# Dealing the TensorE work of one pipeline step anew over its eight slots, with the value products in two pairs

### What does this kernel compute?

```python
def _L0_attn_a_ref(x, ...):                     # HEAD = 16, HD = 8
    kv = _ln(x, kvn_w, kvn_b) @ kv_w + kv_b
    q = (_ln(x, qn_w, qn_b) @ q_w + q_b)
    ...
    qn = _ln(_rotary(q, x, rh_w, rh_b), ln_w, ln_b)
    kn = _ln(_rotary(k, x, rh_w, rh_b), ln_w, ln_b)
    scores = jnp.einsum('bhqd,bhkd->bhqk', qn, kn) / np.sqrt(HD)
    attn = jax.nn.softmax(scores, axis=-1)
    a = jnp.einsum('bhqk,bhkd->bhqd', attn, v)
    a = a.transpose(0, 2, 1, 3).reshape(b, c, dims)
    return a @ out_w + out_b

x = x + _L0_attn_a_ref(_layernorm(x), ...)
x = x + _L0_ffn_ref(_layernorm(x), ...)         # sigmoid(xr W_r) * (relu(xk W_k)^2 W_v)
```

### Which lines change?

On TensorE `pv(2)` and `pv(3)` of a batch run next to each other in slot 0 of the following step, `pv(0)` and `pv(1)` in slot 4. The second half of the q and k projection goes from slot 0 to slot 7 of the step before, `max_t` from slot 0 to slot 2, `fz_t` from slot 3 to slot 2, `on_t` and `z_t` from slot 4 to slot 5, `out_proj` from slot 5 to slot 6. `centre` waits for the sine product only before its second matmul. ScalarE's work follows, and its feed-forward step is split: the ReLU in slot 5, the tanh in slot 6.

```diff
--- before.py
+++ after.py
@@ -419,11 +419,13 @@
 
         def centre(b):
             wait(pe, "cosed", b)
-            wait(pe, "sined", b)
+            if b < 2:
+                wait(pe, "sined", b)
             wait(pe, "square", b - 1)
             wait(pe, "centred", b - 1)
             wait(pe, "gv", b - 7)
             nc.tensor.matmul(psA[:], centre_w[:, 0, :], YC[:], start=True, stop=False)
+            wait(pe, "sined", b)
             nc.tensor.matmul(psA[:], centre_w[:, 1, :], YS[:], start=False, stop=True).then_inc(S["c_ps"], 1)
 
         def var(b):
@@ -504,46 +506,42 @@
             for p in range(NP):
                 if on(c - 2):
                     scores(c - 2, p)
-                    if c == 3 and p > 0:
+                    if c == 3 and p > 2:
                         wait(pe, "mT", 0)
                     keep_busy({2: 1, 3: 1}.get(c, 0), psV[:, 0:T])
                 if on(c - 4):
                     shifted(c - 4, p)
                 if p == 0:
-                    if on(c):
-                        proj_q(c, 1)
                     if on(c - 5):
+                        pv(c - 5, 2)
                         pv(c - 5, 3)
-                    if on(c - 3):
-                        max_t(c - 3)
                 if p == 1:
                     if on(c):
                         centre(c)
                 if p == 2:
                     if on(c - 5):
                         out_t(c - 5)
-                    if on(c - 4):
-                        pv(c - 4, 0)
-                if p == 3:
+                    if on(c - 3):
+                        max_t(c - 3)
                     if on(c - 6):
                         fz_t(c - 6)
+                if p == 3:
                     if on(c):
                         var(c)
                 if p == 4:
                     if on(c - 4):
+                        pv(c - 4, 0)
                         pv(c - 4, 1)
+                if p == 5:
                     if on(c - 5):
                         on_t(c - 5)
                     if on(c + 1):
                         z_t(c + 1)
-                if p == 5:
                     if on(c - 6):
                         ffn_kr(c - 6)
+                if p == 6:
                     if on(c - 5):
                         out_proj(c - 5)
-                if p == 6:
-                    if on(c - 4):
-                        pv(c - 4, 2)
                     if on(c):
                         hr_t(c)
                 if p == 7:
@@ -552,6 +550,7 @@
                     if on(c + 1):
                         proj_v(c + 1)
                         proj_q(c + 1, 0)
+                        proj_q(c + 1, 1)
                 yield c, p
 
         def opening():
@@ -583,10 +582,12 @@
             proj_v(2)
             keep_busy(1)
             proj_q(2, 0)
+            proj_q(2, 1)
 
         opening()
         def closing():
 
+            pv(B - 1, 2)
             pv(B - 1, 3)
             yield B + 4, 0
             fz_t(B - 2)
@@ -698,10 +699,12 @@
             nc.scalar.activation(FC[:, part, :], fz_bank(b), ACT.Copy, scale=vecs[:, 4 + part:5 + part]).then_inc(S["fzT"], 1)
             nc.scalar.activation(FP[:, part, 1:T], fz_bank(b)[:, 0:T - 1], ACT.Copy, scale=past[:, part:part + 1]).then_inc(S["fzT"], 1)
 
-        def ffn_kr(b):
+        def ffn_k(b):
             wait(act, "kr_ps", b)
             wait(act, "kact", b - 1)
             nc.scalar.activation(KR[:], psA[:, 0:T], ACT.Relu).then_inc(S["krelu"], 1)
+
+        def ffn_r(b):
             wait(act, "gv", b - 1)
             nc.scalar.activation(TH[:], psA[:, T:2 * T], ACT.Tanh, scale=0.5).then_inc(S["th"], 1)
 
@@ -712,11 +715,12 @@
                 if p == 1:
                     if on(c - 5):
                         ot(c - 5, 1)
-                    if on(c - 3):
-                        max_parts(c - 3)
                     if on(c):
                         centred(c)
                         squared(c)
+                if p == 2:
+                    if on(c - 3):
+                        max_parts(c - 3)
                 if p == 3:
                     if 0 <= c - 6 < B - 4:
                         fz_t(c - 6, 1)
@@ -724,16 +728,18 @@
                 if p == 4:
                     if on(c - 4):
                         ot(c - 4, 0)
+                if p == 5:
                     if on(c - 5):
                         on_t(c - 5)
                     if on(c + 1):
                         z_t(c + 1)
-                if p == 5:
+                    if on(c - 6):
+                        ffn_k(c - 6)
                     if on(c):
                         spread(c)
                 if p == 6:
                     if on(c - 6):
-                        ffn_kr(c - 6)
+                        ffn_r(c - 6)
                 if p == 7:
                     if on(c):
                         qk_parts(c)
@@ -777,11 +783,13 @@
 
             ot(B - 1, 1)
             yield B + 4, 0
-            ffn_kr(B - 2)
+            ffn_k(B - 2)
+            ffn_r(B - 2)
             on_t(B - 1)
             yield B + 4, 1
             yield B + 4, 2
-            ffn_kr(B - 1)
+            ffn_k(B - 1)
+            ffn_r(B - 1)
             yield B + 4, 3
             yield B + 4, 4
 
```

### What did one profiled run look like?

How to read it: one execution, slowest core, us unless ns; L and a number is a source line. 1 busy time by engine, 2 the same in 40 slices (tenths; PEclk the granted TensorE clock), 3 DMA queues, 4 the chain that set the end, 5 groups by cost and what they waited for, 6 DMA issues and landing times.

```text
span 1345.7 us, 32479 instructions
## 1 busy us (share of the span) xinstructions
PE 1286.9 (96%) x10587; PEld 845.7 (63%) x10587; DVE 1092.2 (81%) x2310; ACT 869.7 (65%) x2184; POOL 505.5 (38%) x816
## 2 busy tenths in 40 slices
PE   6989999999999999988999999999999998999996
PEld 5545555555555555544666666666666665888885
DVE  4789999999999999865878787888788875787875
ACT  2268888888888888875565566556655653656563
POOL 4546666666676766532111111111111100333332
PEclk9999999999999999999999999999999999999998
DMA  2322222222233332210100010000000001233331
GB/s 61 100 77 76 80 79 76 80 83 81 85 93 105 105 81 83 72 35 17 36 25 30 28 51 29 29 29 25 29 29 29 17 17 37 83 86 88 87 88 31
DMA packets 102107, 79.67 MB, mean 59 GB/s; under 512 B 13797, under 2 KB 95270, under 8 KB 101942
## 3 DMA queue, kind: packets, MB, share of 16 engines
q1 hardware_dynamic: 100964, 77.05, 20.0%
q10 hardware_dynamic: 978, 0.54, 0.1%
HBM read 49.76 MB, written 27.79 MB: 58 GB/s over the span
## 4 chain that ended last, share of the span: by engine, by line
PE 49%; issue 1%; DVE 1%; ACT 1%; POOL 0%; POOLq 0%; DVEq 0%; ACTq 0%
PE b_psZ L1447 4%; PE b_psD L1368 4%; PE b_psZ L1379 4%; PE b_g L1431 4%; PE d_psH L1978 4%; PE b_g L1418 4%; PE d_psO L1987 4%; PE b_psM L1480 2%; PE b_psR L1424 2%; PE b_psL L1409 2%; PE b_psR L1440 2%; PE b_psD L1470 2%; PE b_psM L1492 1%; PE d_psV L2019 1%; PE b_psM L1500 1%
## 5 line engine op out<-in xcount | busy, mean ns | idle before, releaser
L827 DVE TENSOR_REDUCE a_MX<-a_psS 128x4 f32<-128x1024 f32 x248 | 302.9, 1221 | 38.6 <-PE a_psS L322 37.1
L630 ACT ACTIVATE a_PT<-a_psE 128x1024 f32<-128x1024 f32 x252 | 260.0, 1032 | 85.0 <-PE a_psE L339 84.8
L1844 POOL TENSOR_TENSOR b_SWB<-b_b2col,b_SW 128x128 f32<-128x128 f32 x65 | 38.8, 597 | 356.1 <-ACT b_SW L1563 356.1
L355 PE MATMUL a_psV<-a_PT,a_VX 128*32 128x256 f32 x2048 | 137.1, 385 | 0.0
L1582 ACT ACTIVATE b_TH<-b_psZ 128x512 f32<-128x512 f32 x65 | 38.9, 598 | 128.1 <-PE b_psZ L1379 124.4
L322 PE MATMUL a_psS<-a_KS,a_QS 48*128 48x256 f16 x992 | 97.6, 275 | 9.4 <-DVE a_MX L827 8.5
L339 PE MATMUL a_psE<-a_QS,a_KS 50*128 50x256 bf16 x1008 | 97.4, 271 | 2.6 <-ACT a_PT L630 2.4
L1602 ACT ACTIVATE b_PR<-b_psL,b_mx 128x128 f32<-128x128 f32 x260 | 93.1, 368 | 1.0
L355 PEld LDWEIGHTS a_psV<-a_PT,a_VX 128*32 128x32 f32 x2048 | 53.4, 109 | 50.8 <-issue 28.5
L1730 DVE SCALAR_TENSOR_TENSOR b_HH<-b_TH,b_psZ 128x512 f32<-128x512 f32 x65 | 44.8, 689 | 44.1 <-ACT b_TH L1582 44.0
L1447 PEld LDWEIGHTS b_psZ<-b_HT,b_w_t 128*128 128x128 f32 x520 | 63.0, 191 | 23.7 <-ACT b_HT L1594 23.7
(11 more groups left out here) (305 smaller groups left out, 3349.5 us busy)
## 6 DMA issues: line engine op xcount, KB each, us to landing
a_KS<-kparts SPq DMA_DIRECT2D x63, 192.0 KB
a_QS<-qparts SPq DMA_DIRECT2D x126, 96.0 KB
qparts<-a_QP SPq DMA_DIRECT2D x64, 96.0 KB, 2.2
a_X<-x_in SPq DMA_DIRECT2D x32, 128.0 KB, 2.3
kparts<-a_KP SPq DMA_DIRECT2D x64, 64.0 KB, 2.1
x<-a_X SPq DMA_DIRECT2D x32, 128.0 KB, 1.8
b_X<-x SPq DMA_DIRECT2D x32, 128.0 KB, 2.1
zT<-b_XT SPq DMA_DIRECT2D x32, 128.0 KB, 2.1
```

Source lines behind the costliest of these rows:

```text
L355: mm = nc.tensor.matmul(psV[32 * h:32 * h + 32, 0:T], VX[:, b % UV, kt, at:at + 32], PT[:, gg, kt, h, :], start=(gg == 0 and kt == 0), sto ...
L630: nc.scalar.activation(PT[:, g % 2, :, h:h + 2, :].rearrange("q k s t -> q s k t"), shifted_banks(b, p), ACT.Exp).then_inc(S["exp"], 1)
L827: nc.vector.reduce_max(MX[:, b % 2, :].rearrange("q (s n) -> q s n", s=2)[:, :, 2 * p:2 * p + 2], score_banks(b, p)[:], AX.X).then_inc(S[" ...
```

### How long did it take before?

| | |
|---|---|
| time, median of 3 runs | 1348.31 us (1348.09 to 1348.59) |
| the profiled execution | 1347.45 us, span 1345.7 us |
| PE busy | 1286.9 us (96%), 10587 matmul records |
| DVE busy | 1092.2 us (81%) |
| ACT busy | 869.7 us (65%) |
| POOL busy | 505.5 us (38%) |
| granted TensorE clock, mean | 0.991 |

### What was predicted before the run?

Each slot was taken as bound by TensorE's work or the loop of scores, maximum and next scores (1.81 us). About 0.7 us saved against idle and exponential waits gave +0.15 us a step, about +4 on 1348: 1352 us, between 1336 and 1361.

### What happened to the run time?

The edit cost 0.52% of the run time.

The changed kernel takes 1354.11 us, median of 4 runs (1353.88 to 1357.64); the kernel before, timed beside it, 1348.2 us (1346.58 to 1348.59). The ratio is 1.0052, with a 95% interval of 1.0037 to 1.0068: slower by half a per cent. The profiled execution has a span of 1352.4 us against 1345.7.

The account below looks back on a forecast made before the run.

Parts of the forecast that it names:

- TensorE's own work would shrink by about half a microsecond a step: TensorE over a full step: five borders removed, which with a vanished wait of 0.17 us saves about 0.7 us a step.
- Five fewer borders between groups of different shape: TensorE, value products no longer beside full-size products: five borders a step removed, each costing about 0.1 us.
- The wait that would vanish: TensorE's wait for the squared ReLU, which now comes earlier: 0.17 us, counted in the 0.7 us a step saved.
- the short slots would give it back: Slots 2, 3 and 6, left with less work than 1.81 us: idle 0.16 + 0.44 + 0.16, nearly 0.8 us.
- the loop of scores and maximum: First phase, scores to maximum to next scores: can set a slot's length, shortest turn 1.81 us, seen in slot 3.
- the exponentials would wait for the pair: Slots 0 and 4: exponentials wait for their slot's first value product, delaying the next shifted product 0.05 to 0.1 us, twice.
- the net: Full step: savings less what is given back, +0.15 us a step, times some 30 steps, about +4 us on 1348.

### Why was the prediction right about the time and wrong about the place?

The change put the four value products of a batch into two pairs and dealt TensorE's other work to the other slots. **The loss of 5.9 us arises in the last four of 34 steps, in which no new batch enters; the full steps last 17.59 us before and 17.58 us after.** With the old order put back in those four steps alone the kernel took 1350.0 us instead of 1354.1, beside 1348.85 for the kernel before, and at the same mean clock of 0.990 the two could not be told apart. The forecast of +4 us was a loss in every full step; that the total came out within 2 us of it is luck.

**That TensorE's own work would shrink by about half a microsecond a step was right in size, but by other parts than named, so the agreement is partly chance.** Five fewer borders between groups of different shape, at 0.1 us each, were to make it. With the row maximum and the exponential both cut to half of the keys, so that neither holds TensorE, the step took 17.09 us in the old order and 16.61 us in the new, 0.48 us less with the same matmuls. It is made of two pairs of value products at 1.87 us where two single ones took 2.00 (the prediction had 1.95 against twice 1.07, which is the length of a record and not the distance to the next start), and of the two halves of a projection that now stand side by side, 0.96 us against 0.53 + 0.63. With scores and shifted products counted as one form, the rows of a step change form 20 times before and 18 times after, so five was a miscount: four changes go with the value products, but `max_t` now stands between two full-size groups and adds two. What costs is the end of a group: a value product took 1.00 us also where the next group, `max_t`, had its own form, 128*32. The Trainium skill's page "TensorEngine Tiling (Array Packing)", section "Key Properties", says that a change of the tiling mode drains TensorE. The 0.13 us at the end of a group of value products fits a drain, but the trace shows it ahead of a group of the same form too, so here it can't be put down to the change of mode alone.

**The wait that would vanish was sized too small.** The prediction took the 0.17 us that one row of the kernel before shows in front of the last product of the feed-forward layer (its squared ReLU comes from GpSimd). The next step's row shows 0.27, and the two values take turns through the full steps:

```profile
368.40 0.71 PE L500 MATMUL a_psA<-a_wv_t,a_KA 128*128 128x128 f32 x4 [0.27 <-POOL a_KA L1139]
```

The slot with it lasted 2.38 us, and 2.06 us with maximum and exponential halved: 0.32 us, of which some is hidden under the modelled end of the record ahead. In the same comparison the old step held 17.59 - 17.09 = 0.50 us of waits in all. With TensorE's own work at 16.61 us a step in the new order, there was 0.98 us a step to gain, not 0.7.

**That the short slots would give it back was right.** Slots 2, 3 and 6 were put at 1.65, 1.5 and 1.65 us of work, against the loop of scores and maximum of 1.81 us. They hold 1.63, 1.54 and 1.65 us when nothing else holds them, and last 1.81, 1.85 and 1.81 us in the changed kernel: 0.65 us idle, where 0.76 was said, since slot 3 came out at 1.85 us and not at the 1.94 that VectorE had taken from one maximum to the next.

**That the exponentials would wait for the pair was right, at twice the price or more.** The prediction gave 0.05 to 0.1 us for each of the two pairs. A third buffer of exponentials took 0.13 us off each of slots 1 and 5, 0.26 us a step.

**The step that failed is the net.** Predicted were 0.7 us saved and nearly 0.9 given back, +0.15 us a step times 30, about +4 us. Measured were 0.98 saved and 0.97 given back (17.58 - 16.61), so nothing. The term that was mis-sized most is the saving, short by 0.28 us, above all for the waits of the old order; the net was smaller than that error. That the total was only 2 us off is owed to a second loss, in the last four steps, that the prediction didn't look for.

**What was not seen: a layout balanced for full steps is unbalanced where the pipeline drains.** In the last four steps projections, `centre` and `var` are gone, and what is left of a slot is shorter than the loop's 1.81 us. One value product fits into that turn: slot 0 of step 33 took 1.78 us with it. Two don't: 2.41 us. Slots 0 and 4 of these steps pay 5.2 us for it in sum, and the other slots, which were relieved, give only part of it back. To this comes `fz_t`, now a slot earlier, ahead of what GpSimd delivers (2.77 us of waiting in one place): back in its old slot in the last four steps it shortened them by 2.6 us in the profiled execution. Yet the total fell only by 0.8 us, from 1354.1 to 1353.3, since a second stretch of slower clock cost 1.6 us. By the traces the order of the last steps costs 5.9 us at full clock, 2.6 by `fz_t` and 3.3 left for the pairs; 0.6 us is made good behind them. That the pairs cost this by the loop of scores and maximum alone is not shown: with maximum and exponential halved, and the loop's turn at 1.28 us, the last four steps still took 65.94 us in the new order against 59.36 in the old. No run changed the pairs alone.

**The clock.** The four steps ran at a mean granted clock of 1.00 before and 0.98 after, that is, with a stretch at the lower level of 1.2 GHz; in it a pair of value products took 2.94 us instead of 1.87, and the slot was 1.5 us longer. Such a stretch does not belong to the new order alone: with the old order put back in these steps one came in step 33 of the profiled execution. In the kernel with the third buffer such a stretch began behind 2.8 us in which TensorE had nothing to do; behind the same wait the changed kernel kept its full clock in the profiled execution. The Trainium skill's page "TensorE: Matmul & The Clock Gate", section "HAM oscillation — how this bites in real kernels", describes this: an idle stretch lets the clock fall and the work behind it starts at the low level. The traces agree on where the clock falls, in the steps with idle stretches, and show that the same wait brings it in one execution and not in another. A run of the changed kernel at a clock of 0.986 took 1357.6 us, those at 0.990 took 1353.9 to 1354.2; the kernel before took 1346.9 to 1347.8 us at 0.992 and 1348.5 to 1349.2 us at 0.990. The clock thus carries about 1 us of the loss, and the order of the last steps the other 5.

### What carries over to other kernels?

In a pipeline of slots, an engine's saved time counts only in slots that it fills: compare each slot's remaining work with the shortest turn of every single-buffered loop through it, here 1.81 us for scores and maximum, and move saved time into no slot that is already under it. Then cost the filling and the draining steps by themselves, since a placement that costs nothing in full steps can lose 5 us in four steps that lack the filler. To find whether an engine has less work or only waits elsewhere, shorten all its partners at once: with one of the two shortened the answer here came out the wrong way round. And when a wait in a draining step is removed, compare the granted clock of that stretch before judging by the total.

### What did the runs show that was not expected?

- A wait can be longer than the idle time on its row: 0.17 and 0.27 us in turn on the rows, 0.32 us by the length of the slot with and without it.
- Taking away the longest single wait, 2.77 us, and one of 0.66 us shortened their slots by 2.6 us and the total by 0.8 us: a second stretch of slower clock took the rest back.
- A shorter maximum gave the old order 14.0 us (1348.85 to 1334.88) and the new order 9.5 us (1354.11 to 1344.62), although the new order has more slots that the maximum holds. In the full steps (0.22 and 0.12 us a step, some 2.5 us of the difference) the exponential, in the queue behind two other ScalarE operations, took over; the rest was not looked into.
